# A macaron transformer layer: first FFN chunk's order on VectorE and ScalarE, all weight differences on VectorE, a second sign buffer, and the QKV weight's steps moved

## The edit

All seven w2 differences move from GpSimd to VectorE. The signs of w3 get a buffer of their own, `wsign_up`, in the place of `xnorm`; `normalised(1)` therefore waits until the `effective` steps of w3 are done. The Newton step of the layer norm takes three instructions for four. The order of the first chunk's steps on VectorE and ScalarE is new. The transposes of the second layer norm all go ahead of the last down tile, into four PSUM banks. The QKV weight's steps are cut in four parts, each behind the low part of a hidden tile (`h_lo`) and behind the `ln_lo` steps.

```diff
+    wsign_up = at("wsign_up", [P, HB * INTER], I8, D0 + 8192)
+    def sign_of(w):
+        return wsign_up if w == 1 else wsign
+    def ln_bank(n, j):
+        return (LNT, LNT + 1, GATE, UP)[j] if n == 1 else LNT + j % 2
 # GpSimd
-        over_partitions(0)
-        for p in range(4):
-            down_difference(p)
-        over_partitions(1)
-        for p in range(4, 7):
-            down_difference(p)
-        over_partitions(2)
-        over_partitions(3)
+        for w in range(4):
+            over_partitions(w)
 # ScalarE
         def sign(w, p):
-            if w:
-                act.wait_ge(weff_ready, SLICES * w)
+            act.wait_ge(diff_ready, first + p + 1)
+            if w == 1:
+                act.wait_ge(lnt_full, TPC)
+            if w == 2:
+                act.wait_ge(weff_ready, SLICES)
...
-        first_silu(4)
-        magnitude(1, 3)
-        for p in range(4):
-            sign(1, p)
-            if p % 2:
-                first_silu(5 + p // 2)
-        first_silu(7)
-        for p in range(SLICES):
-            split_hi(1, p)
-            if p < 6:
-                first_silu(8 + p)
-            magnitude(2, p)
...
+        ln_hi(0, 3)
+        sign(1, 0)
+        magnitude(1, 0)
+        split_hi(0, 0)
...
+        magnitude(1, 1)
+        sign(1, 1)
...
+        magnitude(1, 3)
+        split_hi(0, 6)
+        sign(1, 3)
+        first_silu(7)
+        sign(2, 0)
...
 # VectorE, first chunk
+            if n == 1:
+                dve.wait_ge(weff_ready, 2 * SLICES)
...
         effective(0, 0)
-        for p in range(SLICES):
-            if p + 1 < SLICES:
-                effective(0, p + 1)
-            split_lo(0, p)
-            if p % 2 == 0:
-                difference(1, p // 2)
-            else:
-                base_max(1, p // 2)
+        effective(0, 1)
+        effective(0, 2)
+        split_lo(0, 0)
+        difference(1, 1)
+        split_lo(0, 1)
+        effective(0, 3)
+        base_max(1, 0)
...
         weight_parts(1)
-        base_max(2, 0)
+        difference(2, 0)
         weight_stats(1)
+        difference(2, 1)
         effective(1, 0)
+        split_lo(0, 6)
...
 # VectorE, chunks 1 and 2
                         product(T, t, bufs)
                         h_lo(T, t, bufs)
-                if f == 0 and c == 1:
-                    dve.wait_ge(wq_loaded, 16)
-                    nc.vector.tensor_reduce(part[:, 3, 1:2], wq_raw[:, :], AX.X, ALU.max, apply_absolute_value=True)
...
-                if f == 0 and c == 2:
...
+                    if (f, c, t) == (0, 1, IT - 2):
+                        qkv_bounds()
+                    if (f, c, t) == (0, 1, IT - 1):
+                        qkv_units()
+                    if (f, c, t) == (0, 2, IT - 2):
+                        qkv_low()
+                    if (f, c, t) == (0, 2, IT - 1):
+                        bias_rows()
 # TensorE
-                if t == IT - 3:
-                    ln_transpose(1, 0)
-                    ln_transpose(1, 1)
-            ln_transpose(1, 2)
-            ln_transpose(1, 3)
+                if t == IT - 2:
+                    for n in range(TPC):
+                        ln_transpose(1, n)
```

More of the change, by code:

```diff
@@ L254, in build @@
     ones_ready = sem("ones_ready")
-    diff_ready, diff2_ready = sem("diff_ready"), sem("diff2_ready")
+    diff_ready, wq_unit, wq_bound = sem("diff_ready"), sem("wq_unit"), sem("wq_bound")
     sign_ready, abs_ready = sem("sign_ready"), sem("abs_ready")
@@ L428, in _ @@
         pool.wait_ge(consts_ready, 6)
[L430 to L436, removed]
         def over_partitions(w):
@@ L514, in magnitude @@
             _, slot, first, n, cols = WEIGHTS[w]
-            if w < 2:
-                act.wait_ge(diff_ready, first + p + 1)
-            else:
-                act.wait_ge(diff2_ready, p + 1)
+            act.wait_ge(diff_ready, first + p + 1)
             if first + p:
@@ L526, in sign @@
             _, slot, first, n, cols = WEIGHTS[w]
-            if w:
-                act.wait_ge(weff_ready, SLICES * w)
-            nc.scalar.activation(wsign[:, p * cols:(p + 1) * cols], w_raw[:, w, p * cols:(p + 1) * cols],
+            act.wait_ge(diff_ready, first + p + 1)
+            if w == 1:
+                act.wait_ge(lnt_full, TPC)
+            if w == 2:
+                act.wait_ge(weff_ready, SLICES)
+            nc.scalar.activation(sign_of(w)[:, p * cols:(p + 1) * cols], w_raw[:, w, p * cols:(p + 1) * cols],
                                  ACT.Sign).then_inc(sign_ready, 1)
@@ L541, in ln_hi @@
             nc.scalar.copy(xt_of(n)[0][:, :, j * P:(j + 1) * P],
-                           ps[:, LNT + j % 2, :].rearrange("p (a b) -> p a b", a=HB)).then_inc(xhi_ready, 1)
+                           ps[:, ln_bank(n, j), :].rearrange("p (a b) -> p a b", a=HB)).then_inc(xhi_ready, 1)
         def first_silu(t):
@@ L555, in first_hi @@
             nc.scalar.copy(first_split(t, 0).rearrange("p (a b) -> p a b", a=2), first_tile(t)).then_inc(hhi_ready, 1)
-        for p in range(4):
[L558 to L562, removed]
+        magnitude(0, 0)
+        sign(0, 0)
+        magnitude(0, 1)
+        ln_hi(0, 0)
+        ln_hi(0, 1)
+        sign(0, 1)
+        magnitude(0, 2)
+        magnitude(0, 3)
+        sign(0, 2)
+        sign(0, 3)
+        ln_hi(0, 2)
+        ln_hi(0, 3)
+        sign(1, 0)
+        magnitude(1, 0)
         split_hi(0, 0)
-        magnitude(1, 0)
         split_hi(0, 1)
@@ L569, in _ @@
         magnitude(1, 1)
+        sign(1, 1)
         first_silu(1)
+        first_silu(2)
         split_hi(0, 4)
-        first_silu(2)
+        sign(1, 2)
+        first_silu(3)
+        first_silu(4)
+        magnitude(1, 2)
+        first_silu(5)
         split_hi(0, 5)
-        magnitude(1, 2)
-        first_silu(3)
+        first_silu(6)
+        magnitude(1, 3)
         split_hi(0, 6)
-        first_silu(4)
-        magnitude(1, 3)
-        for p in range(4):
-            sign(1, p)
-            if p % 2:
-                first_silu(5 + p // 2)
-        first_silu(7)
-        for p in range(SLICES):
-            split_hi(1, p)
-            if p < 6:
-                first_silu(8 + p)
-            magnitude(2, p)
-        for t in range(4):
-            first_hi(t)
-        for p in range(SLICES):
-            sign(2, p)
-            if p % 2:
-                first_hi(4 + p // 2)
-        first_hi(7)
[L596 to L599, removed]
+        sign(1, 3)
+        first_silu(7)
+        sign(2, 0)
+        first_silu(8)
+        first_silu(9)
+        magnitude(2, 0)
+        sign(2, 1)
+        first_silu(10)
+        split_hi(1, 0)
+        first_silu(11)
+        split_hi(1, 1)
+        first_silu(12)
+        split_hi(1, 2)
+        magnitude(2, 1)
+        first_silu(13)
+        split_hi(1, 3)
+        magnitude(2, 2)
+        first_hi(0)
+        magnitude(2, 3)
+        split_hi(1, 4)
+        first_hi(1)
+        sign(2, 2)
+        sign(2, 3)
+        sign(2, 4)
+        magnitude(2, 4)
+        first_hi(2)
+        split_hi(1, 5)
+        first_hi(3)
+        magnitude(2, 5)
+        first_hi(4)
+        first_hi(5)
+        split_hi(1, 6)
+        first_hi(6)
+        magnitude(2, 6)
+        first_hi(7)
+        sign(2, 5)
+        sign(2, 6)
+        first_hi(8)
+        first_hi(9)
+        split_hi(2, 0)
+        split_hi(2, 1)
+        first_hi(10)
+        split_hi(2, 2)
+        first_hi(11)
+        split_hi(2, 3)
+        split_hi(2, 4)
+        split_hi(2, 5)
+        first_hi(12)
+        split_hi(2, 6)
+        first_hi(13)
         for j in range(TPC):
@@ L624, in ffn @@
                 if f == 0 and c == 2:
-                    act.wait_ge(dve_chain, WQ_READY)
+                    act.wait_ge(wq_unit, 1)
                     nc.scalar.activation(wq[0][:, :, :].rearrange("p a b -> p (a b)"), wq_raw[:, :], ACT.Copy,
@@ L785, in chain, with norm_rows, norm_seed @@
             dve.wait_ge(dve_chain, steps[0])
-        def norm_stats(n):
+        def norm_rows(n, j):
+            nc.vector.bn_stats(out=stats[:, j, :], in_=x[:, TPC * (n % 4) + j, :]).then_inc(dve_chain, 1)
+            steps[0] += 1
+        def norm_seed(n):
             m = n % 4
[L790 to L793, removed]
             dve.wait_ge(dve_chain, steps[0])
@@ L798, in norm_stats @@
             dve.wait_ge(dve_chain, steps[0])
-            var, y, a, b = (nw[:, i, :] for i in range(4))
+            var, y, a = (nw[:, i, :] for i in range(3))
             chain(nc.vector.tensor_scalar(var, mean_var[:, m, :, 1], EPS, None, ALU.add))
@@ L803, in norm_stats, with norm_newton @@
             chain(nc.vector.tensor_scalar(y.bitcast(I32), a.bitcast(I32), -1, RSQRT_SEED, ALU.mult, ALU.add))
+        def norm_newton(n):
+            var, y, a, b = (nw[:, i, :] for i in range(4))
             for _ in range(3):
                 chain(nc.vector.tensor_tensor(out=a, in0=y, in1=y, op=ALU.mult))
[L806 to L809, removed]
```

(180 more changed lines are left out.)

11 lines of the change are left out of this document (removed).

## What the kernel has to compute

```python
def _binary_diff_weight(w, base):
    d = w - base
    coeff = jnp.mean(jnp.abs(d))
    return base + coeff * jnp.sign(d)

def ffn(x, w1, m1, w2, m2, w3, m3):            # 512 -> 1792 -> 512
    W1, W2, W3 = (_binary_diff_weight(w, m) for w, m in ((w1, m1), (w2, m2), (w3, m3)))
    return (silu(x @ W1.T) * (x @ W3.T)) @ W2.T

x = x + 0.5 * ffn(layernorm(x), ...)
x = x + attention(layernorm(x), w_qkv, b_qkv, w_dense, b_dense)   # 32 heads of 16, 8 KV heads, RoPE, causal blocks
x = x + 0.5 * ffn(layernorm(x), ...)
```

## Where the time went without the edit

| | us |
|---|---|
| measured, median of 3 (lowest to highest) | 1590.66 (1590.39 to 1592.07) |
| the profiled execution's own time | 1592.39 |
| its span in the profile | 1590.7 |
| TensorE busy, whole span | 1474.8 (93%) |
| VectorE / ScalarE / GpSimd busy, whole span | 873.8 / 643.4 / 149.9 |

### Profiler output for the unedited kernel

The page is one execution under the profiler, slowest core; times in us unless marked ns, Lnnn a source line. Parts: engine busy times, 40 slices in busy tenths (PEclk is TensorE's granted clock), DMA queues, the critical chain, the costliest instruction groups (busy, mean ns, idle before and its releaser), DMA issues.

```text
span 1590.7 us, 25041 instructions
## 1 busy us (share of the span) xinstructions
PE 1474.8 (93%) x9584; PEld 659.8 (41%) x9584; DVE 873.8 (55%) x1375; ACT 643.4 (40%) x903; POOL 149.9 (9%) x217
## 2 busy tenths in 40 slices
PE   0788999899999987799999999989999999999998
PEld 0233444344444443334343444324444444444443
DVE  7979432432544476899999999923431422412212
ACT  4464111121122254388888888781211112112111
POOL 0320000000000143012121212210000000000000
PEclk9989999999999998599999999999999999999999
DMA  9501800000000001000000000024000000000000
GB/s 389 195 0 53 354 0 0 1 0 0 1 0 1 1 1 34 1 2 2 2 2 3 2 3 2 2 102 177 0 0 0 28 0 0 27 0 1 27 0 27
DMA packets 16459, 57.38 MB, mean 36 GB/s; under 512 B 4848, under 2 KB 4848, under 8 KB 15856
## 3 DMA queue, kind: packets, MB, share of 16 engines
q1 hardware_dynamic: 16368, 56.11, 9.1%
HBM read 40.63 MB, written 15.20 MB: 35 GB/s over the span
## 4 chain that ended last, share of the span: by engine, by line
PE 83%; DVE 9%; ACT 3%; issue 3%; DMA 0%; POOL 0%; DVEq 0%; ACTq 0%; POOLq 0%
PE ps L1232 32%; PE ps L1253 16%; PE ps L1491 9%; PE ps L1406 7%; PE ps L1472 5%; PE ps L1393 3%; PE ps L1589 3%; PE ps L1279 2%; PE ps L1226 1%; DVE rowmax L1120 1%; PE ps L1501 1%; DVE wbase L877 1%; ACT probs L706 1%; PE ps L1365 1%; DVE w_raw L842 1%
## 5 line engine op out<-in xcount | busy, mean ns | idle before, releaser
L1232 PE MATMUL ps<-xt_hi,w_all 128*128 128x512 f16 x896 | 283.3, 388 | 42.3 <-DVE w_all L883 19.7
L706 ACT ACTIVATE probs<-ps 128x1024 f32<-128x1024 f32 (+3 forms) x384 | 294.1, 814 | 48.5 <-PE ps L1472 45.5
L1120 DVE TENSOR_REDUCE rowmax<-ps 128x2 f32<-128x1024 f32 (+3 forms) x208 | 237.1, 1140 | 15.7 <-PE ps L1414 7.4
L971 DVE SCALAR_TENSOR_TENSOR hb<-ps,scal,silub 128x512 f32<-128x512 f32 x56 | 42.0, 751 | 266.6 <-PE ps L1232 266.6
L1406 PE MATMUL ps<-ka,qa 48*128 48x512 f16 (+3 forms) x768 | 165.7, 345 | 15.4 <-DVE rowmax L1120 9.2
L1232 PE MATMUL ps<-xt_lo,w_all 128*128 128x512 f16 x448 | 173.9, 388 | 0.0
L1491 PE MATMUL ps<-probs,vs 128*32 128x512 f32 (+3 forms) x1536 | 164.4, 500 | 1.4 <-ACT ctx_sb L725 0.8
L1232 PEld LDWEIGHTS ps<-xt_hi,w_all 128*128 128x128 f16 (+1 forms) x896 | 89.4, 100 | 155.9 <-issue 46.0
L1124 DVE TENSOR_REDUCE rowmax<-ps 128x1 f32<-128x512 f32 x192 | 131.2, 684 | 16.3 <-PE ps L1406 13.5
L1472 PE MATMUL ps<-qa,ka 50*128 50x512 f16 (+3 forms) x768 | 133.3, 330 | 3.7 <-ACT probs L706 3.0
L1253 PE MATMUL ps<-w32b_all,hhib 128*128 (+1 forms) x448 | 133.3, 379 | 0.0
(11 more groups left out here) (154 smaller groups left out, 2160.8 us busy)
## 6 DMA issues: line engine op xcount, KB each, us to landing
spill<-w_all SPq DMA_DIRECT2D x1, 10752.0 KB, 28.8
w32b_all<-spill SPq DMA_DIRECT2D x1, 7168.0 KB, 20.9
x<-x_in SPq DMA_DIRECT2D x4, 1024.0 KB, 5.3
y_out<-x SPq DMA_DIRECT2D x4, 1024.0 KB, 4.2
wbase<-m1t SPq DMA_DIRECT2D x4, 896.0 KB, 12.7
w_raw<-w1t SPq DMA_DIRECT2D x4, 896.0 KB, 14.2
wbase<-m3t SPq DMA_DIRECT2D x4, 896.0 KB, 24.3
w_raw<-w3t SPq DMA_DIRECT2D x4, 896.0 KB, 24.3
```

What stands on the lines that cost most here:

```text
L706: nc.scalar.activation(probs[u % PBUF][:, 2 * pair:2 * pair + 2, 0:q1 - q0], wide(("scores", g, (u, pair)))[:, :, 0:q1 - q0], ACT.Exp, sca ...
L971: nc.vector.scalar_tensor_tensor(out=bufs["h"][u][:, :], in0=ps[:, UP, :], scalar=scal[:, 1:2], in1=bufs["silu"][u][:, :], op0=ALU.mult, o ...
L1120: nc.vector.tensor_reduce(dst, src, AX.X, ALU.max).then_inc(pair_taken, 1)
L1232: last = mm(ps[:, bank, :], w[a][:, k, bass.ts(t, P)], xt[b][:, k, :], start=(k == 0 and n == 0), stop=(k == HB - 1 and n == 2))
```

## On the chip

New time over old: 0.9728, so faster.

The changed kernel takes 1547.83 us (median of 4, 1547.70 to 1548.25) against 1590.99 us before: 43.2 us less, ratio 0.9728 with a 95% interval of 0.9712 to 0.9745.

A forecast was written before the change was run, and what follows sets the result against it. TensorE, held by weight making in the first chunk, was the bound in later chunks; VectorE would pace the changed first chunk. 1590.7 - 15 (first chunk) - 9 (QKV steps) = 1567 us, range 1557 to 1578.

The forecast's parts named there:

- the QKV steps: Chunks 1 and 2: moved behind `h_lo`, they fit into a tile's 7.8 us of TensorE work, saving 9 us.
- The first step that failed: First chunk: TensorE's largest wait, 18.2 us, stands before w3's first low slice, behind four late signs and slowed VectorE steps.
- 28 us in all: First chunk: 109 us of matmuls between 47 and 183.8 us leave some 28 us lost to waits and lower clock.
- The second step that failed: First chunk: nearly always busy VectorE paces it from near 46 us, ending near 169 us, 15 us saved.
- The better bound: First chunk: TensorE's 504 down matmuls at 0.216 us each need 109 us.
- GpSimd's differences: First chunk: moved to VectorE, they give back 13 us of slowdowns and cost 8 us, 5 us net.
- The second sign buffer: First chunk: it lets w3's signs run early, which takes most of the 18.2 us wait.
- the 1 us allowed: QKV steps' part of the saving: the clock of 0.91 adds about 1 us.
- The slower case: First chunk: silu or split behind a late difference stalls TensorE, chunk ends 15 us later, 1596 us; slower given 0.02.

## Afterwards

### Why the prediction was wrong in size: VectorE's order, more than its load, held the first chunk

**The main cause.** Of the 43.2 us, 13.0 us are the QKV steps (measured alone, 1591.8 to 1578.8 us) and some 30 us the first chunk (the traces put it at 31.5 us). In the first chunk TensorE stood because VectorE, which takes its steps in the order of the program, did the steps with a late deadline ahead of those TensorE was waiting for. With VectorE in its old order and ScalarE's changed, the fifth up tile waited 6.2 us for the first multiplication by silu, which stood behind five slices of w3 and all seven differences of w2; in the changed kernel that step stands behind two slices, and no up tile waits. Of the first chunk's 30 us, 8.4 us came with the move of w2's differences to VectorE in the old order, 2.2 us with w3's early signs and ScalarE's order, and 6.4 us with one change of VectorE's order, each measured. The remaining 13.3 us are what the whole new order adds to that; that they are VectorE's too is for the most part argued. (With each run compared with the kernel before on its own chip, the last two terms are 7.2 and 12.5 us.) The runs bear on it from three sides:

- With VectorE's new order in place, three other parts, undone one at a time, hardly matter. With w3's signs taken late, as the single buffer forces it, it took 1547.2 us; with ScalarE's silus of the w1 stage back in their old places 1548.1 us; with w2's differences back on GpSimd 1550.7 us; all against 1547.8 us.
- Three parts given to the old kernel bring 10.5 of the 30 us while VectorE keeps its order: differences on VectorE 8.4 us, early signs 0.4 us more, a new order on ScalarE 1.8 us more, together 1580.5 us.
- With VectorE's multiplications by silu (`first_product`) moved ahead of w2's differences and the low parts of h moved back, nothing else, the time fell by another 6.4 us to 1574.1 us: 14.0 us of waits for them went, and 7.6 us came back as a wait for w2's first slice.

From there to the changed kernel without its QKV gain (1547.8 + 13.0 = 1560.8 us) 13.3 us are left. The traces show 11.6 us of gaps that the changed kernel lacks (7.64, 2.04, 1.61 and 0.31 us), with the lower clock behind the long one. That VectorE's other steps do this, pulled into its idle time (95.1 us busy between 20 and 120 us, against 90.1 us in the run with the products early and 83.7 us before), is read from the traces; no run took them alone, and none put VectorE's old order back into the changed kernel. Not all of it is VectorE's: the gap of 1.61 us stands behind the second layer norm's transposes, whose place on TensorE the change also moved. And in the run with the products early, 4.0 us of VectorE's idle time are waits for ScalarE's high parts of w1, so ScalarE's new order at the start of w1 may have a share. How much is open.

**The first step that failed: where the 18.2 us wait stands.** The prediction put TensorE's largest wait ahead of w3's first slice, behind late signs, and the start of the chunk near 47 us. The view of waits gives a line and a length, not a place. The timeline has the same wait, 18.16 us, just ahead of 41.09 us: it is the wait for w1's very first slice, and the changed kernel starts its first tile at 41.26 us as well. The row names the line that writes any low slice, and the same line serves all three weights. The 47 us came from a row of the chain of waits, which passes from TensorE to VectorE where VectorE is the later one; its first VectorE row is not TensorE's start. The idle time to be won was 24.1 us of gaps and 7.9 us of slow matmuls between 41 and 186 us, not 28 us in all. These are the gaps to look for, and most name a silu or a product:

```profile
81.61 0.59 PE L1232 MATMUL ps<-xt_hi,w_all 128*128 128x512 f16 x1 [5.28 <-ACT first_h L549]
103.18 0.58 PE L1232 MATMUL ps<-xt_hi,w_all 128*128 128x512 f16 x1 [5.79 <-ACT first_h L549]
```

**The second step that failed, and the one that made the size wrong: VectorE's pace.** The prediction counted 31, 9, 40, 5 and 39 us of VectorE's work from 46 us on, 124 us, and let the chunk end near 169 us. In the changed kernel the first low slice starts at 39.8 us and the last one ends at 142.7 us, 102.9 us later, TensorE has one gap of 0.48 us, and chunk 1 begins at 154.96 us. So VectorE took 102.9 us for the 124 us counted, and the count began 6 us late. VectorE's timeline splits the 21 us by stage: about 25.5 us for w1 where 31 were counted, 9.4 to w3's first low slice for 9, 35.0 for w3 for 40, 5.7 for 5, and 27.3 for w2 for 39. In w1, two `effective` steps and w3's first difference (1.2, 1.2 and 1.9 us) now run ahead of the first low slice, and the last low slice (1.2 us) later. In w2, most of the second layer norm, which was counted ahead of the end of w2's slices and is about 9 us long, lies behind it. The better bound was the other one: 109 us of matmuls from 41 us on end at 150 us, and the chunk came within 5 us of it. VectorE is busy 20.00 of 20 us from 40 to 60 and from 120 to 140 us and still no limit, since its steps come in the order in which they are needed. That is 31.5 us gained where 15 us were forecast.

**GpSimd's differences: right mechanism, size between two measurements.** Moving w2's differences to VectorE was to give 5 us net, since VectorE's steps no longer slow down beside GpSimd. The trace of the kernel before has six such slow steps, as estimated. The part alone gave 8.4 us in the old order, and undoing it cost 2.8 us in the new one, where only 2.95 us of waits reached TensorE. A low-part step beside GpSimd took 3.30 us and 1.20 us alone. The Trainium skill, page "SBUF — State Buffer", section "Who interferes with whom", says that a VectorE instruction with two SBUF inputs contends with a GpSimd instruction that reads SBUF, and that a reduction never does. By that rule, the trace agrees: with the differences back on GpSimd, the steps with two inputs took 3.37 and 4.17 us beside them, where they take 1.28 and 2.02 us alone, and a reduction beside GpSimd took 2.02 us, as it does alone.

**The second sign buffer: wrong.** By letting w3's signs run early it was to take most of the 18.2 us. That wait stands ahead of w1's first slice, where w3's signs have no part. Early signs brought 0.4 us in the old kernel with the differences on VectorE, and w3's late signs cost nothing in the new one.

**The QKV steps: right, and too small.** Forecast were 9 us, from waits of 6.5 and 2.3 us and about 1 us of slower matmuls; these add up to 9.8. The part alone gave 13.0 us, 11.7 us of them found in the traces. The chains of the two kernels show 9.0 us in chunk 1 alone: the last down tile ahead of the transposes starts at 266.74 us before and 235.25 us after, 31.5 us apart, and the one behind at 293.07 and 252.54 us, 40.5 us apart. The end of chunk 3, by the first rotated parts at 543.7 and 500.5 us, is 43.2 us apart, so chunk 2 gives 2.7 us. The mis-sized term that the traces show is what follows a wait. Chain of waits of the kernel before:

```profile
266.74 2.59 PE ps L1253 x12
...
276.74 3.35 DVE part L1020
...
286.26 0.70 DVE xt_lo L827
...
287.09 1.94 PE ps L1226 x8
289.03 4.04 PE ps L1232 x12
293.07 2.59 PE ps L1253 x12
```

Eight transposes take 1.94 us where they take 0.87 us after, and twelve matmuls 4.04 us where 2.59 us are usual, 2.5 us together against the 1 us allowed. The mean granted clock of the 40 us from 280 us on was 0.91, and 1.00 after. The Trainium skill, page "TensorE: Matmul & The Clock Gate", section "What's actually happening", says that the clock is set by how busy TensorE has been recently; by that rule, the trace agrees, as the slower matmuls stand right behind this wait of 6.5 us. The forecast that the moved steps fit behind `h_lo` held: TensorE has no wait there after.

**The slower case** (a silu or split in front of which a late difference stands, 1596 us) did not come: TensorE has one gap of 0.48 us in the first chunk, and it names no silu.

### What to carry to other kernels

In a stage where one engine serves many consumers in program order, list for each of its steps when TensorE needs it (which bank it frees, which slice it makes), and sort by that; here moving work off GpSimd gave 8.4 us of some 30 while that line stayed in its old order, and signs taken early from a second buffer 0.4 us. Moving one kind of step ahead is not enough when the line is long: 14.0 us of waits gone left 7.6 us at the next weight, which the changed kernel, with VectorE's idle time filled, does not have. And before pricing a wait, find its place in the timeline: a helper's line says neither which call nor when.

### What was not expected of the hardware

The longer waits of TensorE here, 3.8 to 6.5 us, cost more than their length. After the gap of 5.79 us ahead of 103.18 us the first tile took 4.9 us where a tile of 12 matmuls takes 2.6 us: most of its matmuls follow each other at 0.43 us, the others at 0.22 us, which goes with the clock's two levels, 1.2 and 2.4 GHz. Behind the gaps of 1.4 to 1.5 us from 135 to 144 us they follow at 0.22 us at once, and the granted clock reads 1.00 there. Of the 31.5 us gained in the first chunk 7.9 us are not gaps, and for the most part such slower matmuls. With the gaps of 1 us and more gone, the granted clock reads 1.00 in every stretch of the first chunk, and only the chunk's first tile, behind a wait of 9.3 us, still runs slowly.
